# Score-stack selector products cut to 32 rows, with the folded weight's columns reordered

**Trace summary.** One profiled execution on the slowest core, in us unless ns is written; L12 is line 12 of the kernel. 1 busy time (PEld: TensorE's weight loads), 2 busy tenths in 40 slices (PEclk: granted clock), 3 DMA queues, 4 the chain that ended last, 5 costly groups with the idle time before them and its releaser, 6 DMA issues.

```text
span 266.2 us, 5611 instructions; the slowest of 8 cores (264.3 to 266.2 us)
## 1 busy us (share of the span) xinstructions
PE 228.7 (86%) x2103; PEld 160.4 (60%) x2103; DVE 212.1 (80%) x490; ACT 151.2 (57%) x348; POOL 103.2 (39%) x102
## 2 busy tenths in 40 slices
PE   0798998898897878538799999999997999899993
PEld 0343343333353564214677778877897888789992
DVE  7686878999998598999599899968795776486553
ACT  2426776787876655889865764555542442632220
POOL 6712444000002100397798988878882001000000
PEclk9999999999999999956799999999999999999998
DMA  5999800000000000000000000000000000000000
GB/s 127 226 241 252 275 5 1 4 1 3 3 1 0 2 2 0 1 0 0 2 0 2 1 4 2 2 0 2 2 0 2 2 4 0 0 0 23 0 2 20
DMA packets 9962, 8.11 MB, mean 30 GB/s; under 512 B 3600, under 2 KB 8784, under 8 KB 9936
## 3 DMA queue, kind: packets, MB, share of 16 engines
q1 hardware_dynamic: 9504, 7.74, 11.4%
q10 hardware_dynamic: 432, 0.02, 0.1%
HBM read 7.46 MB, written 0.26 MB: 29 GB/s over the span
## 4 chain that ended last, share of the span: by engine, by line
PE 62%; DVE 17%; ACT 12%; issue 4%; DMA 2%; SPq 1%; ACTq 0%; POOL 0%; DVEq 0%
PE bank L1059 55%; ACT left L669 4%; PE bank L1304 4%; ACT right L620 2%; DVE left L963 2%; DMA left<-in_L_attn_W_o_u 2%; DVE NM L835 1%; DVE xn L799 1%; DVE left L946 1%; PE bank L1228 1%; DVE fsum L939 1%; ACT left L673 1%; ACT NMT L608 1%; DMA right<-NMT 1%; DVE acc L1038 1%
## 5 line engine op out<-in xcount | busy, mean ns | idle before, releaser
L1059 PE MATMUL bank<-right 128*32 128x256 f32 (+3 forms) x496 | 52.8, 356 | 6.2 <-DVE NM L835 2.2
L835 DVE TENSOR_REDUCE NM<-bank 128x1 f32<-128x512 f32 x64 | 40.6, 683 | 7.0 <-PE bank L1059 7.0
L1059 PEld LDWEIGHTS bank<-right 128*32 128x32 f32 (+2 forms) x496 | 20.0, 102 | 35.5 <-DVE NM L835 10.3
L620 ACT ACTIVATE right<-bank 128x512 f32<-128x512 f32 x64 | 34.6, 593 | 8.0 <-PE bank L1059 7.7
L532 POOL TENSOR_TENSOR left<-left,frec 128x1024 f32<-128x1024 f32 x16 | 30.7, 1921 | 3.6 <-DVE frec L940 3.4
L1059 PE MATMUL bank<-right,w 128*128 128x256 f32 x128 | 30.6, 382 | 0.3 <-DVE right L1025 0.3
L714 ACT ACTIVATE right<-bank 128x256 f32<-128x256 f32 x32 | 12.2, 384 | 26.5 <-PE bank L1059 21.7
L1025 DVE TENSOR_TENSOR right<-right,bank 128x256 f32<-128x256 f32 x32 | 13.3, 420 | 15.3 <-ACT right L714 15.1
L1059 PE MATMUL bank<-left 128*128 128x128 f32 x160 | 22.5, 289 | 3.4 <-ACT left L690 2.6
L1059 PEld LDWEIGHTS bank<-right,w 128*128 128x128 f32 x128 | 23.1, 191 | 3.2 <-DVE right L1025 0.7
L963 DVE RECIPROCAL left<-left 128x128 f32<-128x128 f32 x16 | 15.1, 942 | 11.3 <-ACT left L696 11.2
(11 more groups left out here) (212 smaller groups left out, 451.6 us busy)
## 6 DMA issues: line engine op xcount, KB each, us to landing
w<-in_L_ffn_W SPq DMA_DIRECT2D x2, 1024.0 KB, 10.0
left<-in_L_attn_Wq SPq DMA_DIRECT2D x1, 512.0 KB, 5.8
left<-in_L_attn_Wk SPq DMA_DIRECT2D x1, 512.0 KB, 6.7
wv<-in_L_attn_Wv SPq DMA_DIRECT2D x1, 512.0 KB, 4.7
wo<-in_L_attn_Wo SPq DMA_DIRECT2D x8, 64.0 KB, 4.3
right<-NMT SPq DMA_DIRECT2D x32, 1.0 KB
left<-in_L_wmod SPq DMA_DIRECT2D x1, 384.0 KB, 7.4
xin<-in_L_attn_x SPq DMA_DIRECT2D x1, 256.0 KB, 3.5
```

Source lines behind the costliest of these rows:

```text
L620: nc.scalar.activation(PT[:, 2 * (q % 2):2 * (q % 2) + 2, x, :], bank[3 + p % 3][:, :].rearrange("p (c t) -> p c t", c=2), ACT.Exp, scale= ...
L835: nc.vector.tensor_reduce(NM[:, i, h:h + 1], bank[u % 3][:, :], AX.X, ALU.max, negate=True).then_inc(S["s1_red"], 1)
L1059: return nc.tensor.matmul(o, l, r, start=start, stop=stop)
```

**Old kernel.**

| what | value |
|---|---|
| time, median of 3 runs | 271.01 us (269.32 to 271.19) |
| time of the profiled execution | 268.47 us |
| span of its slowest core (cores: 264.3 to 266.2) | 266.2 us |
| TensorE matmul busy | 228.7 us (86%) |
| VectorE busy | 212.1 us (80%) |
| ScalarE busy | 151.2 us (57%) |
| GpSimd busy | 103.2 us (39%) |
| mean granted TensorE clock, slowest core | 0.971 |

**Reference program.**

```python
mod = (_silu(L0_c) @ L0_wmod).reshape(L0_c.shape[0], 6, 1, -1)
h = _layernorm(x, axis=-1) * (1 + ca) + sa
# _L0_attn_ref: H, D = 16, 8; R_QKV = 32
qkv = x @ W_qkv_v.T @ W_qkv_u.T
q, k, v = jnp.split(qkv, 3, axis=-1)
scores = jnp.einsum('bhtd,bhsd->bhts', q, k) * scale
attn = jax.nn.softmax(scores.astype(jnp.float32), axis=-1).astype(q.dtype)
y = jnp.einsum('bhts,bhsd->bhtd', attn, v)
y = y @ W_o_v.T @ W_o_u.T
x = x + ga * y
# then an FP4 feed-forward, a linear attention of 16 heads, a mixture of 8 experts
```

**Change tried.** Head pair j now takes its channels from rows 32 (j mod 4) to 32 (j mod 4) + 31 alone. In `turn_wu` the columns of the turned low-rank weight are written in another order for queries and keys, so that pairs j and j + 4 lie in one block of 32 rows; this is three copies where one was. `sel` shrinks from 16 to 4 heads' width, and its clearing with it; its copies read a folded 32-column identity, which one new VectorE reduction makes. The number of products and their 512 streamed columns stay as they are.

```diff
-                nc.gpsimd.memset(right[:, 13312:16384], 0.0).then_inc(S["sel_clear"], 1)
+                nc.gpsimd.memset(right[:, 13312:14080], 0.0).then_inc(S["sel_clear"], 1)
...
                 act.wait_ge(S["wuT_ps"], 1)
-                nc.scalar.copy(wuT[:, :], bank[0][0:R0, :]).then_inc(S["wuT_ready"], 1)
+                nc.scalar.copy(wuT[:, 2 * C:], bank[0][0:R0, 2 * C:])
+                for s in range(2):
+                    ins = nc.scalar.copy(wuT[:, s * C:(s + 1) * C].rearrange("r (x y e) -> r y x e", x=4, y=2),
+                                         bank[0][0:R0, s * C:(s + 1) * C].rearrange("r (y x e) -> r y x e", x=4, y=2))
+                ins.then_inc(S["wuT_ready"], 1)
...
                 dve.wait_ge(S["sel_clear"], 1)
+                step(nc.vector.tensor_reduce(ident32[:, :], ident[:, :].rearrange("p (x c) -> p c x", x=4), AX.X, ALU.add))
...
-                            src = ident[:, :].rearrange("p (h d) -> p h d", d=D0).unsqueeze(2).broadcast_to([P, H0, hi - lo, D0])
+                            src = ident32[:, :].rearrange("p (h d) -> p h d", d=D0).unsqueeze(2).broadcast_to([P, 4, hi - lo, D0])
...
                     for part in range(3):
-                        ins = mm(dst[:, :], sel[:, s, part, 2 * j:2 * j + 2].rearrange("p b c -> p (b c)"), parts[:, 3 * s + part, :],
+                        rows = slice(32 * (j % 4), 32 * (j % 4) + 32)
+                        ins = mm(dst[:, :], sel[rows, s, part, 2 * (j // 4):2 * (j // 4) + 2].rearrange("p b c -> p (b c)"), parts[rows, 3 * s + part, :],
                                  part == 0, part == 2)
```

More of the change, by code:

```diff
@@ L276, in build @@
         ident, identb = sb("ident", [P, P]), sb("identb", [P, P], BF16)
-        ones_rows = sb("ones_rows", [P, 1])
+        ones_rows, ident32 = sb("ones_rows", [P, 1]), sb("ident32", [P, 32])
         causal, expo, iota8 = sb("causal", [P, P]), sb("expo", [P, NT]), sb("iota8", [P, E1])
@@ L338, in build @@
         OT, YT = right[:, 12288:12800], right[:, 12800:13312]
-        sel = right[:, 13312:16384].bitcast(BF16).rearrange("p (s n h c) -> p s n h c", s=2, n=3, h=H0)
+        sel = right[:, 13312:14080].bitcast(BF16).rearrange("p (s n h c) -> p s n h c", s=2, n=3, h=4)
         parts = right[:, 16384:17920].bitcast(BF16).rearrange("p (k t) -> p k t", k=6)
```

**Effect.** New time over old: 1.0294, so slower.

The changed kernel takes 278.25 us (277.47 to 279.08) where the kernel before, on the same chip, took 270.36 us (269.32 to 271.19). The ratio is 1.0294, with a 95% interval of 1.0236 to 1.0353. This lies outside the predicted range.

A forecast was written before the change was run, and what follows sets the result against it. TensorE was taken to set the pace where the selector products run. The early copies' +0.35 us and the seams' -1.0 us sum to -0.65 us, giving 270.4 us, range 268.4 to 272.2.

The forecast's parts named there:

- by itself saves nothing: Selector products on TensorE: number and 512 streamed columns unchanged, about 0.22 us each, so fewer rows alone save 0 us.
- The gain at the seams: Between score and selector products on TensorE: overlap saves half to all of a 0.22 us slot in seven periods, 0.8 to 1.5 us.
- the rival it took as a large surprise: Selector stage gains up to ScalarE's and VectorE's pace, 0.4 us a period, near 268 us; faster by over 1%: 0.09.
- The early copies: Weight's copy ahead of the fold's product: one of 0.58 us becomes three, some 0.9 us, 0.35 us more on the chain.
- The strongest rival on the slow side: Each of 48 selector products pays its 0.10 us load, +4.8 us, about 275.5 us; slower by over 1%: 0.08.

**Why the prediction was wrong.**

**The main cause.** The prediction was 270.4 us and the kernel took 278.25 us. Selector products on 32 of the array's 128 rows brought TensorE's granted clock from 1.00 to 0.50, from about 20 us for 27.3 or 30.7 us, on all eight cores, in the stage where TensorE sets the pace. With the products put back on 128 rows, and everything else of the change kept, the clock stayed at 1.00 there and the kernel took 270.20 us against 269.20 us for the kernel before on that chip, ratio 1.0046, where the change as made has 1.0294. The Trainium skill, page "TensorE: Matmul & The Clock Gate", Part 1, says that a monitor of the engine's activity gates its clock between 1.2 and 2.4 GHz; these traces agree, as the clock records of all cores show 0.50 and 1.00 and nothing between.

**The step that failed** was that fewer rows "by itself saves nothing" and so costs nothing either: the prediction priced a product at 0.22 us with either number of rows and took the clock of 1.00 as given. Neither its sum nor its rivals had a term for the clock. At full clock that price is right: three 32-row products in a row took 0.82 us, as three 128-row ones had. At half clock the stage's 47 matmuls took 15.37 us instead of 10.71 us, 4.66 us more, and with the rest of the low stretch the loss came to 7.1 us at the end of the setup and to 8.0 us at the end of the first attention. From there it stayed between 8.0 and 8.2 us up to the issue of the last store. The slowest core's span grew by 1.1 us more, of which 0.8 us are that store's landing (2.8 us after its issue instead of 2.0); the prediction had no term for this either, and its cause is open.

**The gain at the seams** was right in kind and somewhat small: 0.8 to 1.5 us were expected from products that share the array, over seven periods. With the first pair's products on all rows and the rest on 32, one core kept its full clock up to 33.9 us and covered the way from the fold's copy to the last setup copy in 24.9 us, where the kernel before took 26.7 us: 1.8 us; on a second such core it was 1.4 us. The prediction looked for the overlap between score and selector products. It came between two stacks: the key stack of one head pair and the query stack of the next use different blocks of 32 rows. One period, a pair of score products and two stacks, fell from 1.73 to 1.08 us, and four in a row averaged 1.34 us; a period whose two stacks lay on one block stayed at 1.72 us. The average of 1.34 us is 0.39 us below the old period, which is what the prediction had put on the rival it took as a large surprise, a gain up to the pace of ScalarE and VectorE, 0.4 us a period, near 268 us. Two maxima on VectorE take 1.29 us, so that little more could be gained. The Trainium skill, page "TensorE: Matmul & The Clock Gate", Part 3, says that loads and matmuls on different row groups of the array can overlap; the trace agrees, with six 32-row loads within 0.34 us of busy time and the next score loads 1.08 us after the last. In the changed kernel this gain only softened the loss: periods of about 2.2 us at half clock, where doubling 1.73 us would give 3.5.

**The early copies** were oversized: 0.35 us more were expected for three copies in place of one, and they took 0.69 us against 0.58 us, 0.11 us more. The working was loose too: three copies of 0.27 us come to 0.81 us and not 0.9, and even 0.9 us is 0.32 us above 0.58. **The strongest rival on the slow side** had been that products on one block can't load their next weights behind the running one, for 275.5 us. It named the right side, but by luck and not by what happens: at full clock six products on one block took the 1.72 us of before, and on two blocks the periods got shorter.

**Rivals.** That an idle stretch before 20 us, or the shifted start, brought the clock down is ruled out: with 128-row products, the same early start and a gap of the same length (1.57 us between weight loads) it did not fall before 36 us on any core. That the low clock merely went along with slow products is ruled out by a core that ran 32-row products for ten microseconds at 1.00, faster than 128-row ones. In that one execution of one program the core with 6.8 us at half clock had a span of 267.4 us and the one with 27.3 us a span of 273.8 us. How the low clock goes with the number of rows is seen once more with 64 rows: 3.4 to 13.7 us at 0.50 from around 20 us on seven cores, none before 36 us on the eighth.

**What stays open.** The variant on 128 rows is still 0.5% above the kernel before. On its slowest core 0.9 of 1.9 us stand beside a longer low stretch of the clock at 127 us (6.8 us, before 3.4), and the rest comes up behind the last store's issue; the store lands later on all cores whenever the change or a variant of it runs, and nothing was run on that. Why some cores keep their clock through the same products longer than others. Why one 128-row product added ahead of each stack of 32-row ones made the kernel slower still (291.48 us) and the low stretch longer on most cores: the 32 rows bring the clock down, but how much full-row work brings it back these runs don't tell. And whether the 1.8 us would reach the end if the clock held throughout: on the two cores that had it at the end of the setup, a stretch at half clock from 33.4 or 33.9 us took it back. Such a stretch, at 36.5 to 37.3 us, came with 128-row products as well, on two cores and on one core of the kernel before, so that the 32 rows need not be its cause.

**What to carry to other kernels.**

Before cutting the rows of products in a stage that TensorE bounds, count what the stage costs at half clock as well: a product on 32 rows streams as long as one on 128 and drives a quarter of the array, and here the clock was halved for 27 to 31 us. Cutting rows pays only through products that then run side by side, so compare that gain (1.8 us here) with the clock's loss (8 us), and read the granted clock of every core, slice by slice, in the first profile after such a change. If cores that run one program come apart in span, look for the time at which each one's clock falls.

**What the runs showed of the hardware that was not expected.**

- The granted clock stayed at 0.50 under TensorE work without a pause, 12.00 of 12.00 us busy between 24 and 36 us, when the products drove 32 rows. With the first pair's products on 128 rows, one core fell from 1.00 to 0.50 in the midst of such work, at 28.6 us, after 4.60 of 4.60 us busy. With 64 rows the clock was down around 20 us for 3.4 to 13.7 us on seven cores, with 128 rows on none.
- Once down with 32-row products, it stayed down for 27.3 or 30.7 us, through stacks and score products, and came back between 48.0 and 51.2 us, 5.0 to 7.9 us after the last setup copy had started.
- Adding 16 full products of 512 columns lengthened the low stretch on six cores to 41 to 44 us and cost 13 us over the changed kernel (291.48 against 278.25 us, on two chips).
- Two accumulations of three products, each on its own block of 32 rows and into its own bank, took three slots of 0.22 us together, in a period of 1.08 us; on one block they took six, in a period of 1.72 us.
- The last store of 8 cores landed 2.4 to 2.8 us after its issue with the change and 1.8 to 2.0 us before it, though its instruction is the same.
- Two copies of 32 x 128 elements from PSUM took 0.33 us together behind a longer one, where a single copy of 128 columns had shown 0.27 us.
